# A selective scan and expert layer on eight cores: a ring of seven step buffers, u*D seeded into PSUM, and sums one step behind

### What is the reference?

```python
x_and_res = x @ W_in                       # [B, L, 4096]
xi, res = split(x_and_res, 2)
xi = silu(causal_conv4(xi) + conv_b)       # called u in the kernel
B, C = split(xi @ W_xproj, 2)              # 16 states each
delta = softplus(xi @ W_dt + b_dt)
A = -exp(A_log)                            # one per state
def step(h, u_i, d_i, B_i, C_i):           # over 4096 positions
    h = h * exp(d_i * A) + d_i * B_i * u_i
    y_i = sum(h * C_i, over the 16 states)
y = y + xi * D_param
x = layernorm(x + (y * silu(res)) @ W_out)
x = layernorm(x + top-2-of-16 experts(x) + shared experts(x))
```

### Which lines change?

dBu, the state h and the product share a ring of seven buffers; the scan runs in place in carrying chunks, and the product overwrites dBu in real ones. Delta moves from two buffers of a chunk to a ring of six quarters. ScalarE writes u*D into the PSUM sum before the quarter's products are added (`seed_y`), so `combine` keeps one operation; it now stands behind the scan of state 1. TensorE sums the product of the step before; ScalarE evicts the projections of the step before. The cast of u to bf16 goes to ScalarE for carrying chunks and stays on GpSimd, in two halves, for real ones. dt and B/C of real chunks come later and closer together. Two fewer tiles of x are preloaded for the tail.

```diff
-NPRE = 10
+NPRE = 8
-NB = 3
-NY = 2
+NB = 7
+LAGY = 1
+NCOMB = 1
+ND = 6
+def bc_step(k):
+    return 38 if k + 1 >= PK else 30 + shift(k)
 def dt_step(k, c):
+    if k + 1 >= PK:
+        return 39 + (23 * c) // 16
     return 46 + c if k == 0 else 32 + (29 * c) // 16
...
+    def buffer_free(e, st):
+        p = st - NB
+        if p >= NR0:
+            e.wait_ge(s_ya, p - NR0 + 1)
+        elif p >= 0:
+            e.wait_ge(s_car, p + 1)
...
(GpSimd)
-        cast_u(0)
-            if s == 28 + shift(k) and k + 1 < NK:
-                cast_u(k + 1)
+            if PK <= k + 1 < NK and s in (22, 36):
+                cast_u(k + 1, s // 36)
-            if st >= NB:
-                ge.wait_ge(s_scan, st - NB + 1)
+            buffer_free(ge, st)
-                if n == (11 if k == 0 else 8):
+                if n == (11 if k == 0 else 6):
                     prepare(q + 1)
-                if n == 13:
+                if n == 15:
                     carry_in(q + 1)
...
(TensorE)
+        def sum_y(st):
+            if st < NR0:
+                return
+            r, n = st - NR0, st % NST
+            product_done(te, r)
+            if n == 0:
+                te.wait_ge(s_yd, r // NST + 1)
+            for zb in range(2):
+                mm = te.matmul(YB[:, zb * 512:(zb + 1) * 512], sid128[:],
+                               hb[st % NB][:, zb * 512:(zb + 1) * 512],
+                               start=False, stop=(n == NST - 1), skip_group_check=True)
+            mm.then_inc(s_ya, 1)
+                sum_y(k * NSTEP + s - LAGY)
...
(ScalarE)
+        def seed_y(q):
+            k, qd, r = q // 4, q % 4, q - 4 * PK
+            if r == 0:
+                se.wait_ge(s_scan, max(t for t in range(NR0) if decay_slot(t) == 2) + 1)
+            else:
+                se.wait_ge(s_g, r)
+            for c in range(QC):
+                ct = qd * QC + c
+                ins = se.activation(out=YB[:, c * TA:(c + 1) * TA],
+                                    in_=u_b[k % 2][:, ct * TA:(ct + 1) * TA],
+                                    func=AF.Copy, scale=Dp_c[:, ct:ct + 1])
+            ins.then_inc(s_yd, 1)
         def dense(k, s):
+            if s > 0:
+                for key in stage_at(k, s - 1):
+                    evac(key)
             softplus_at(k, s)
-            for key in stage_at(k, s):
-                evac(key)
-                if s == 26 + shift(k):
-                    silu_u(k + 1)
+                for half in range(2):
+                    if s == (13 if half == 0 and k + 1 >= PK else 26) + shift(k):
+                        silu_u(k + 1, half)
-                if s == 12:
+                    if s == (13, 26)[half]:
...
+            if st >= NR0 and n == NCOMB:
+                seed_y(q)
...
(VectorE)
         def combine(q):
             ve.wait_ge(s_ya, NST * (r + 1))
-            for c in range(QC):
-                ct = qd * QC + c
-                ve.scalar_tensor_tensor(
-                    out=YB[:, c * TA:(c + 1) * TA],
-                    in0=u_b[k % 2][:, ct * TA:(ct + 1) * TA],
-                    scalar=Dp_c[:, ct:ct + 1],
-                    in1=YB[:, c * TA:(c + 1) * TA],
-                    op0=ALU.mult, op1=ALU.add).then_inc(s_cb, 1)
-            ve.wait_ge(s_cb, QC * (r + 1))
...
-            if r >= NST and n == 0:
+            if r >= NST and n == NCOMB:
                 combine(q - 1)
```

More of the change, by code:

```diff
@@ L88, in stage_at @@
             out.append(("cv", k + 1, f // 3))
-        if f == 30:
+        if s == bc_step(k):
             out.append(("bc", k + 1, 0))
@@ L204, in build_nc @@
     xib = sf("xib", [128, CT * TA], BF16)
-    d_b = [sf(f"d{i}", [128, CT * TA], F32) for i in range(2)]
+    dring = sf("dring", [128, ND * QW], F32)
     flag_col = sf("flag_col", [128, 1], F32)
@@ L216, in build_nc @@
     du = [sf(f"du{i}", [128, QW], F32) for i in range(2)]
-    dBu = [sf(f"dBu{i}", [128, QW], F32) for i in range(NB)]
-    ym = [sf(f"ym{i}", [128, QW], F32) for i in range(NY)]
-    h_b = ym[0:2]
+    hb = [sf(f"hb{i}", [128, QW], F32) for i in range(NB)]
     bcl = [sf(f"bcl{i}", [128, 2 * TA], F32) for i in range(NST)]
@@ L288, in build_nc @@
     YB = PP[:, 2 * QW:3 * QW]
+    d_of = lambda q: dring[:, (q + 2) % ND * QW:((q + 2) % ND + 1) * QW]
     quarter = lambda buf, qd: buf[:, qd * QW:(qd + 1) * QW]
@@ L310, in build_nc @@
     s_xib = S("s_xib")
+    s_xibr = S("s_xibr")
     s_d = S("s_d")
@@ L327, in build_nc @@
     s_ym = S("s_ym")
+    s_yd = S("s_yd")
+    s_bits = S("s_bits")
     s_ya = S("s_ya")
-    s_cb = S("s_cb")
     s_g = S("s_g")
@@ L342, in build_nc @@
     s_eps = S("s_eps")
-    s_onef = S("s_onef")
     s_bsp = S("s_bsp")
@@ L404, in weights_here, with u_cast, product_done @@
             e.wait_ge(s_w[r][i], 16 * (j // DEPTH[r] + 1 - lead_stores[r][i]))
+    def u_cast(e, k):
+        if is_real(k):
+            e.wait_ge(s_xibr, 4 * (k - PK + 1))
+        else:
+            e.wait_ge(s_xib, 4 * (k + 1))
+    def product_done(e, r):
+        e.wait_ge(s_ym, r + 1)
+    def buffer_free(e, st):
[4 more added lines that the diff above has]
+            e.wait_ge(s_car, p + 1)
     def load_g(sy, j):
@@ L428, in cast_weights, with cast_u @@
             ge.dma_start(out=wslot[r][j % dep], in_=wsrc[r][i]).then_inc(s_wc[r][j % dep], 16)
[L430 to L433, removed]
+        def cast_u(k, half):
+            ge.wait_ge(s_mm, USE[("dt", k - 1, CT - 1)] + 1)
+            for qd in (2 * half, 2 * half + 1):
                 ge.wait_ge(s_u, 4 * k + qd + 1)
-                ge.tensor_copy(quarter(xib, qd), quarter(u_b[k % 2], qd)).then_inc(s_xib, 1)
+                ge.tensor_copy(quarter(xib, qd), quarter(u_b[k % 2], qd)).then_inc(s_xibr, 1)
         def prepare(q):
@@ L443, in prepare @@
                 ge.wait_ge(s_hc, q - 1)
-            ge.tensor_tensor(du[q % 2][:], quarter(d_b[k % 2], qd), quarter(u_b[k % 2], qd),
+            ge.tensor_tensor(du[q % 2][:], d_of(q), quarter(u_b[k % 2], qd),
                              ALU.mult).then_inc(s_du, 1)
-            d0 = ct3(quarter(d_b[k % 2], qd))[:, :, 0:1].rearrange("p c o -> p o c")
+            d0 = ct3(d_of(q))[:, :, 0:1].rearrange("p c o -> p o c")
             ge.tensor_tensor(nc4(zt[q % 2][:]), d0.broadcast_to([128, NST, QC]),
@@ L495, in pool_front @@
             cast_weights(("xi", 0, p))
-        cast_u(0)
         load_x(1)
-        for p in range(2, 4):
-            cast_weights(("dt", 0, 2 * p))
         ge.wait_ge(s_negA, 1)
@@ L506, in pool_front @@
             q, n = st // NST, st % NST
-            if k == 0 and s in (12, 28):
-                for p in range(2):
-                    cast_weights(("dt", 0, (8 if s == 12 else 12) + 2 * p))
+            if k == 0 and s in (0, 1, 12, 13, 28, 29):
+                cast_weights(("dt", 0, {0: 4, 1: 6, 12: 8, 13: 10, 28: 12, 29: 14}[s]))
             if k == 2 and s == 2:
@@ L521, in pool_front @@
             ge.wait_ge(s_du, q + 1)
-            if st >= NB:
-                ge.wait_ge(s_scan, st - NB + 1)
-            ge.tensor_tensor(ct3(dBu[st % NB][:])[:, :, 1:TA], ct3(du[q % 2][:])[:, :, 1:TA],
+            buffer_free(ge, st)
+            ge.tensor_tensor(ct3(hb[st % NB][:])[:, :, 1:TA], ct3(du[q % 2][:])[:, :, 1:TA],
                              bcl[n][:, 1:TA].rearrange("p (o t) -> p o t", o=1)
@@ L562, in load_bc @@
                 if last >= NR0:
-                    sy.wait_ge(s_ym, last - NR0 + 1)
+                    product_done(sy, last - NR0)
                 else:
@@ L645, in sp_front @@
                 sy.wait_ge(s_dA, NS - NSTEP)
+                sy.wait_ge(s_z, NQ - 4)
                 sy.wait_ge(s_hc, NQ - 4)
@@ L656, in sp_front @@
             if k + 1 < NK:
-                if s == 32 + shift(k):
+                if s == bc_step(k) + 2:
                     store_bc(k + 1)
-                if s == 34 + shift(k):
+                if s == bc_step(k) + 4:
                     load_b0(k + 1)
@@ L700, in run @@
                 te.wait_ge(s_wxp, 16)
-                te.wait_ge(s_xib, 4 * (k + 1))
+                u_cast(te, k)
                 for q in range(CT):
@@ L716, in run @@
                 mm.then_inc(s_mm, 1)
-        te.wait_ge(s_const, 64)
+        def sum_y(st):
[10 more added lines that the diff above has]
+            mm.then_inc(s_ya, 1)
+        te.wait_ge(s_const, 64)
+        for zb in range(2):
+            for i in range(4):
+                mm = te.matmul(YB[:, zb * 512 + i * 128:zb * 512 + (i + 1) * 128], sid128[:], sid128[:],
+                               start=(i == 0), stop=(i == 3))
+        mm.then_inc(s_bits, 1)
         for k in range(-1, NK):
@@ L722, in pe_front @@
                     run(key)
[L723 to L733, removed]
+                sum_y(k * NSTEP + s - LAGY)
+        for st in range(NS - LAGY, NS):
+            sum_y(st)
     def act_front(se):
@@ L754, in evac @@
                     se.wait_ge(s_du, 4 * (k - 1))
-                    se.wait_ge(s_xib, 4 * (k - 1))
```

(90 more changed lines are left out.)

### Where does the old version spend its time?

The page is one execution under the profiler, slowest core; times in us unless marked ns, Lnnn a source line. Parts: engine busy times, 40 slices in busy tenths (PEclk is TensorE's granted clock), DMA queues, the critical chain, the costliest instruction groups (busy, mean ns, idle before and its releaser), DMA issues.

```text
span 4180.7 us, 57142 instructions; the slowest of 8 cores (4144.2 to 4180.7 us)
## 1 busy us (share of the span) xinstructions
PE 2602.5 (62%) x12729; PEld 1469.4 (35%) x12773; DVE 3273.6 (78%) x2187; ACT 2131.3 (51%) x4876; POOL 2779.7 (66%) x1556
## 2 busy tenths in 40 slices
PE   3354444444444467777777878777787765777870
PEld 2243332333323343343444434334443321333430
DVE  1678888888888898878889989898998999552226
ACT  2566666666666665445454555546455444210215
POOL 1889999999999986656667666666766766011003
PEclk7686776767767689999999999999999999988995
DMA  7653545635444346663736537455441312215876
GB/s 160 169 178 113 162 116 170 162 114 167 118 142 129 89 142 116 146 137 82 161 89 166 152 81 170 102 144 141 108 121 58 86 40 94 94 57 188 293 252 239
DMA packets 197736, 569.58 MB, mean 136 GB/s; under 512 B 21624, under 2 KB 87928, under 8 KB 175248
## 3 DMA queue, kind: packets, MB, share of 16 engines
q1 hardware_dynamic: 164736, 433.44, 33.8%
q0 software_dynamic: 32656, 132.36, 15.2%
HBM read 529.25 MB, written 154.14 MB: 163 GB/s over the span
## 4 chain that ended last, share of the span: by engine, by line
DVE 38%; issue 26%; POOL 11%; PE 10%; DMA 8%; ACT 3%; DVEq 1%; another core or an unknown queue 1%; SPq 0%; POOLq 0%; ACTq 0%
DVE PP L944 23%; DVE ym L944 9%; POOL dBu L524 8%; PE PP L1182 3%; DVE ym L954 2%; DMA RA<-wbd 2%; DMA r<-xs 2%; PE PP L1076 2%; PE PP L730 2%; DMA RA<-wbx 1%; PE PP L1133 1%; DVE PP L920 1%; PE PP L712 1%; POOL xib L435 1%; PE PP L682 1%
## 5 line engine op out<-in xcount | busy, mean ns | idle before, releaser
L524 POOL TENSOR_TENSOR dBu<-du,bcl 128x1020 f32<-128x1020 f32 x1024 | 2377.2, 2345 | 450.4 <-DVE PP L944 449.7
L944 DVE TENSOR_TENSOR_SCAN ym<-PP,dBu 128x1024 f32<-128x1024 f32 x512 | 1168.4, 2289 | 288.7 <-POOL dBu L524 266.8
L730 PE MATMUL PP<-ym,sid 128*128 128x512 f32 x2048 | 1046.5, 637 | 492.6 <-DVE ym L954 492.6
L944 DVE TENSOR_TENSOR_SCAN PP<-PP,dBu 128x1024 f32<-128x1024 f32 x512 | 1171.6, 2288 | 64.6 <-POOL dBu L524 52.4
L819 ACT ACTIVATE PP<-d,negA 128x1020 f32<-128x1020 f32 x1024 | 1124.9, 1099 | 2.3 <-issue 1.2
L712 PE MATMUL PP<-xib,RA 128*128 128x256 bf16 x4096 | 575.2, 303 | 315.6 <-ACT d L773 210.2
L954 DVE TENSOR_TENSOR ym<-PP,bcl 128x1024 f32<-128x1024 f32 x512 | 626.8, 1224 | 116.4 <-DVE PP L944 78.7
L730 PEld LDWEIGHTS PP<-ym,sid 128*128 128x128 f32 x2048 | 364.3, 198 | 974.5 <-issue 972.1
L712 PEld LDWEIGHTS PP<-xib,RA 128*128 128x128 bf16 x4096 | 434.4, 108 | 502.3 <-issue 416.8
L831 ACT ACTIVATE carry<-PP 128x4 f32<-128x4 f32 x512 | 88.1, 172 | 857.3 <-DVE ym L954 857.0
L682 PE MATMUL PP<-xb,RA 128*128 128x256 bf16 x3072 | 446.2, 308 | 105.2 <-ACT d L773 37.9
(11 more groups left out here) (153 smaller groups left out, 1839.8 us busy)
## 6 DMA issues: line engine op xcount, KB each, us to landing
RA<-wbd SPq DMA_DIRECT2D x120, 1024.0 KB, 6.6
RA<-wbx SPq DMA_DIRECT2D x184, 512.0 KB, 4.2
bcl<-bc_hbm SPq DMA_DIRECT2D x128, 256.0 KB, 6.5
wre<-Wre POOLq DMA_DIRECT2D x16, 2048.0 KB, 17.4
RA<-wbc SPq DMA_DIRECT2D x120, 256.0 KB, 3.1
ys<-r SPq DMA_DIRECT2D x48, 512.0 KB, 9.2
xs<-g SPq DMA_DIRECT2D x26, 768.0 KB, 7.4
bcl<-bc_hbm SPq DMA_DIRECT2D x128, 128.0 KB, 5.6
```

What stands on the lines that cost most here:

```text
L524: ge.tensor_tensor(ct3(dBu[st % NB][:])[:, :, 1:TA], ct3(du[q % 2][:])[:, :, 1:TA], bcl[n][:, 1:TA].rearrange("p (o t) -> p o t", o=1) .br ...
L730: mm = te.matmul(YB[:, zb * 512:(zb + 1) * 512], sid128[:], ym[r % NY][:, zb * 512:(zb + 1) * 512], start=(n == 0), stop=(n == NST - 1))
L944: ve.tensor_tensor_scan(out=hout, data0=dec[b], data1=dBu[st % NB][:], initial=0.0, op0=ALU.mult, op1=ALU.add).then_inc(s_scan, 1)
```

### What were the times without the change?

| what | value |
|---|---|
| median of 3 runs (range) | 4190.38 us (4180.21 to 4202.65) |
| the profiled execution's time | 4182.21 us |
| its span on the slowest core | 4180.7 us |
| VectorE busy | 3273.6 us (78%) |
| GpSimd busy | 2779.7 us (66%) |
| TensorE busy | 2602.5 us (62%) |
| ScalarE busy | 2131.3 us (51%) |

### Faster or slower?

Change in run time: -3.6%.

| | before | after |
|---|---|---|
| median, us (range) | 4193.08 (4180.21 to 4202.65, 4 runs) | 4044.22 (4038.24 to 4088.73, 4 runs) |
| ratio to before | | 0.9642, 95% interval 0.9607 to 0.9677 |
| span of the profiled execution, slowest core | 4180.7 | 4043.2 |

What follows compares the result with a forecast made beforehand. GpSimd was taken to set the pace in the first half, VectorE in the second. From 4190 us, 57 and 48 us gained and 3 us lost at start and tail gave 4088 us, range 4035 to 4150.

Steps and rivals of the forecast that it cites:

- the small term for the start: Start and tail: later weight casts and two fewer preloaded tiles lose perhaps 3 us.
- cast of u off GpSimd: First half: casts and the Silu wait leave GpSimd, about 8.2 us per chunk, 57 us over seven chunks.
- the ring's cover: First half: ScalarE, 65% busy, has room for the cast, and seven buffers cover its burst.
- u*D off VectorE: Second half: four multiplies per quarter leave VectorE, about 1.9 us with their wait, 7.6 per chunk, 61 over eight.
- Real chunks net: Second half, all gains and losses together: 48 us gained.
- The plain step: Second half: scan and product follow each other on VectorE every 3.60 us; no gain claimed there.
- GpSimd's stall behind the late cast: Second half: this stall goes, some 3.5 us of the 7 us per chunk of other stalls.
- The growth of the Silu block: Second half, step 13: ScalarE's Silu block grows by two Silus, 2.1 us.
- The 2 us booked for the seed: Second half: TensorE becomes tight and waits for the seed each quarter, returning some 2 us per chunk.
- the way to a loss: Second half: squeezed, late TensorE costs 14 us or more per chunk, about 4200 us; chance of slower 0.05.

### Why was the prediction right, and where it was too small?

It forecast 4088 us, 102 us below the 4190 it started from; the kernel takes 4044.22 us, 149 us below its 4193.08. The gain has two main causes: in the first half, which only carries the state, the cast of u no longer holds GpSimd up (61 us, with a ring deep enough to cover ScalarE's burst), and in the second half VectorE no longer does the four u*D multiplies (7.8 us per steady chunk) and issues one wait less per step (4.5 us per chunk). The prediction had the first two; the wait is in no term of it, and the small term for the start had the wrong sign. (Steady chunks are chunks 11 to 14.)

**Carrying chunks: cast of u off GpSimd, forecast 57 us, measured 61.2 us.** GpSimd sets the pace there. With the cast put back on GpSimd alone, a carrying chunk took 172.0 us instead of 163.9 (173.1 before). The forecast took the ring's cover for granted and was right to count on it: with GpSimd held to three steps ahead a chunk took 169.6 us, since VectorE stands still for 9.05 us while ScalarE makes four Silus, four casts and two table loads. The table loads are 1.28 us each in the trace. The Trainium skill ("ScalarE: Activation LUTs", section "What ACT_TABLE_LOAD costs") states about 1,283 ns for the load, and there the trace agrees; the further 1,380 ns of drain that it states for every switch do not show here, where the first Silu starts 0.01 us behind the load and ScalarE was idle for 0.1 us in all ahead of six such loads.

**Real chunks: u*D off VectorE, forecast 7.6 us per chunk, measured 7.8 in the steady ones.** The step with the combine stood 2.87 us above a plain step before and 0.92 after, 1.95 us per quarter and 7.8 us per chunk; with u*D put back on VectorE alone the steady chunks went from 241.6 to 249.4 us. This is the main cause of the gain in real chunks. Forecast for all eight were 61 us; with u*D back they took 47 us longer, since chunks 8 to 10 changed by only 2.9, 0.9 and 4.3 us.

**Real chunks net: forecast 48 us, measured 75.7 us.** This is the term that was mis-sized: 6 us per chunk forecast, 9.5 measured on the mean of eight, 11.2 in chunks 12 to 14 (252.2 to 241.0 us). Part of it is arithmetic: the terms that the prediction names (7.6 and 3.5 us gained, 2.1 and 2 lost per chunk) give 7.0 us per chunk and 56 us, not 48, and it does not say where the other 8 went. With the missing wait they give 11.5, near the 11.2; chunk 8, below, takes the mean of all eight down to 9.5. The lengths of the steps split it:

- The plain step was taken as fixed at 3.60 us. It is 3.53 now, 64 x 0.07 = 4.5 us per chunk. VectorE has one wait less between the scan and the product h*C; with one such wait put back, though always met, the step took 3.60 us again and the steady chunks 4.3 us more. The trace before had shown the 0.17 us of idle ahead of every product, and its chain of work shows the two waits in it, where after has one (DVEq is VectorE's sequencer; the first is the kernel before):

```profile
2380.34 0.02 DVEq L949
2380.36 0.05 issue
2380.41 0.02 DVEq L953
2380.43 0.04 issue
2380.47 0.06 DVE ym L954
```

```profile
2603.58 0.02 DVEq L998
2603.60 0.04 issue
2603.65 0.06 DVE hb L999
```

The Trainium skill ("Perfetto Trace Analysis", section "Identifying Dependency Chains") says that an instruction that waits on several engines may have extra semaphore instructions ahead of it. The two sequencer pieces ahead of the product fit that; the 0.07 us is this case's.
- The combine step gave 7.8 us.
- The other stalls came to 10.2 us per chunk before (1.08 at step 9, 1.64 at 14, 7.43 at 27) and 11.2 after (3.44 at 15, 3.95 at 17, 3.05 at 28, rest 0.8), so 1 us is lost, where the forecast's terms give 0.6. GpSimd's stall behind the late cast was to give back 3.5 us: the 7.43 us at step 27 went and 3.05 us behind ScalarE at step 28 came, 4.4 us net. The growth of the Silu block was about right (1.8 us, from 1.64 to 3.44, forecast 2.1). The 2 us booked for the seed met 3.95 us at step 17 that have another cause (next paragraph), so that the sum of the stalls came out near is partly luck.

**TensorE held up by the seed: forecast 2 us per chunk, and as the way to a loss 14 us.** The wait exists (92.9 us of TensorE's time in an 800 us stretch), but the one-step lags of sum and eviction keep it off VectorE. Without the lags the steady chunks took 249.8 us instead of 241.6, and 4117.36 us in all. So the lags pay for the seed: with u*D moved and no lags the steady chunks are as long (249.8 us) as with u*D on VectorE and the lags in (249.4), and 8.2 us longer than with both (241.6). No run has u*D on VectorE and no lags, so what the lags are worth by themselves is not known. What the prediction had as a stall of the seed, the 3.95 us of waiting for the last sum at step 17, stayed when u*D was back on VectorE (4.28 us) and went when the lags were taken out. In the trace TensorE stands 2.04 us just before, for a bank that ScalarE has not evicted during its Silus; that this is the reason is read from the trace and was not tested:

```profile
2516.58 1.88 PE L750 MATMUL PP<-hb,sid 128*128 128x512 f32 x4
2520.50 1.91 PE L705 MATMUL PP<-xb,RA 128*128 128x256 bf16 x16 [2.04 <-ACT sres L814]
```

**Start and tail: forecast 3 us lost, measured 17.5 us gained up to the end of chunk 0 and 1.5 us lost in the tail.** The later weight copies were booked as a cost. Up to the end of chunk 0 they are a gain: before, GpSimd stood 24.32 us ahead of its first du until a weight store had landed, though that du does not use those weights; now du goes first and 9.95 us of that wait remain. With the copies put back alone chunk 0 ended 12.1 us later, but the whole run took 4045.47 us, which its interval does not tell from 4044.22, and in the traces the mean span of the cores was only 4.5 us longer; so how much of the gain at the start reaches the end is not shown. The other 5 us of the start were not taken apart.

**Chunk 8 is 3.7 us slower**, which no term had. At step 25 VectorE stands 20.7 us on the slowest core, 15 to 21 on the eight. There TensorE waits for a load of weights: the four loads of that kind issued in those 45 us took 28.6 us to land at the median (4.2 in the whole run), while the software queue, with the copy of the output weights, held the engines for 61.8% of the time:

```profile
1560.13 3.57 PE L705 MATMUL PP<-xb,RA 128*128 128x256 bf16 x16 [21.89 <-DMA RA<-wbx]
```

```profile
q0 software_dynamic: 112, 3.15, 61.8%
...
RA<-wbx SPq DMA_DIRECT2D x4, 512.0 KB, 28.6
```

The copy was in the kernel before too, at the same step, and the loads beside it were as slow (32.1 us at the median of two), yet VectorE did not stand there, and stood 8.4 us at most, at step 44. The deeper ring is not the reason: with GpSimd held to three steps ahead of the scan the stall was as long and chunk 8 took 260.5 us. Why the stall grew was not tested otherwise.

### What carries over to other kernels?

Before a change of buffers, count what stands between two dependent instructions of the engine that sets the pace: a wait there cost 0.07 us, though it was met, and times 512 steps that is 36 us, a quarter of the gain. A deeper ring and work moved to another engine are to be costed together, since 1.1 and 3.5 us apart became 9.2 us together; the same holds for the seed that makes TensorE wait and the lag that hides it. Where an engine issues a transfer ahead of its own work, look at what the transfer waits for before asking what it moves: a copy that was not needed yet delayed the first step by 19 us. Then look whether the time reaches the end: of these 19 us the traces show 4.5 at the end.

### What was not expected of the hardware?

- A semaphore wait that had long been met cost VectorE 0.07 us between a scan and its dependent product (gap 0.10 to 0.17 us).
- TensorE's granted clock fell to 0.50, its level of 1.2 GHz, right after it had waited for the seed. In after, four matmuls of the sum took 1.88 us in other steps and 3.75 us behind an idle time of 7.06 us. The timeline, and the windows just before and right behind the idle time (stretch, length, busy us of PE, PEld, DVE, ACT, POOL, granted clock, DMA share, GB/s):

```profile
2651.64 3.75 PE L750 MATMUL PP<-hb,sid 128*128 128x512 f32 x4 [7.06 <-ACT PP L895]
```

```profile
2630.00:2644.00 14.00, 13.63 (x66) 7.57 (x65) 13.58 (x9) 8.12 (x20) 11.76 (x7) 1.00 0.27 98
2651.00:2655.00 4.00, 3.36 (x4) 1.32 (x5) 3.90 (x3) 3.42 (x8) 0.00 (x0) 0.50 0.50 60
```

  From 2000 to 2400 us the granted clock was 0.91 in after and 0.95 before, and 0.92 with u*D back on VectorE, so the seed's wait is at most a part of that.
